# Three boundaries between the stages of a fused transformer kernel: the weight fold in halves, maxima in another place, stacks by TensorE

**Profile.** The page is one execution under the profiler, slowest core; times in us unless marked ns, Lnnn a source line. Parts: engine busy times, 40 slices in busy tenths (PEclk is TensorE's granted clock), DMA queues, the critical chain, the costliest instruction groups (busy, mean ns, idle before and its releaser), DMA issues.

```text
span 1153.3 us, 20027 instructions
## 1 busy us (share of the span) xinstructions
PE 953.8 (83%) x6292; PEld 638.8 (55%) x6324; DVE 868.8 (75%) x2224; ACT 581.5 (50%) x1034; POOL 561.2 (49%) x939
## 2 busy tenths in 40 slices
PE   5899999999999998867888887853981578788888
PEld 2477777777777776745454544422880335354435
DVE  2889987998699869996887989853114599887953
ACT  3367755775677564732454544541630145455551
POOL 2088738873787477841434343314606543443320
PEclk9999999999999998977998988955995599999999
DMA  5000000000000000263313131003312531313101
GB/s 149 1 1 1 1 1 1 0 0 0 1 0 0 0 20 1 58 124 124 79 41 89 31 99 58 10 10 29 73 46 58 134 79 42 99 32 90 42 1 37
DMA packets 60663, 47.99 MB, mean 42 GB/s; under 512 B 14332, under 2 KB 56992, under 8 KB 60576
## 3 DMA queue, kind: packets, MB, share of 16 engines
q1 hardware_dynamic: 57888, 42.40, 13.9%
q0 software_dynamic: 2688, 4.54, 2.5%
HBM read 33.70 MB, written 12.58 MB: 40 GB/s over the span
## 4 chain that ended last, share of the span: by engine, by line
PE 53%; DVE 28%; issue 7%; POOL 4%; DMA 3%; ACT 3%; SPq 2%; another core or an unknown queue 1%; DVEq 0%; ACTq 0%; POOLq 0%
PE work L947 9%; PE scores L985 7%; PE values L1007 7%; PE work L956 6%; DVE MX L1759 6%; PE values L1021 5%; PE scores L981 3%; PE work L1134 3%; DVE sums L1806 3%; PE values L1345 2%; PE scores L986 2%; DVE yT L1802 2%; DVE QS L1783 2%; DVE MX L1755 2%; DMA KS<-k_pieces 1%
## 5 line engine op out<-in xcount | busy, mean ns | idle before, releaser
L1501 ACT ACTIVATE PS<-scores 128x512 f32<-128x512 f32 x320 | 186.4, 599 | 175.0 <-PE scores L981 173.0
L840 POOL TENSOR_SCALAR_AFFINE_SELECT PS<-PS 128x256 f32<-128x256 f32 (+1 forms) x320 | 117.5, 375 | 246.3 <-ACT PS L1501 244.6
L832 POOL TENSOR_TENSOR PL<-full,PH 128x512 fp32r<-128x512 f32 x160 | 205.4, 1284 | 29.3 <-POOL full L820 28.8
L1759 DVE TENSOR_REDUCE MX<-work 128x1 f32<-128x512 f32 (+2 forms) x384 | 177.0, 505 | 43.4 <-PE work L958 42.8
L956 PE MATMUL work<-KS,QS 72*128 72x512 bf16 (+3 forms) x512 | 147.5, 331 | 38.0 <-DMA KS<-k_pieces 22.3
L1476 ACT ACTIVATE full<-scores 128x512 f32<-128x512 f32 x160 | 95.5, 597 | 108.2 <-PE scores L986 75.1
L981 PE MATMUL scores<-QS,KS 108*128 108x384 bf16 (+3 forms) x512 | 130.0, 317 | 21.1 <-ACT PS L1501 10.6
L1751 DVE CUSTOM_DVE_ANT_0 work<-work,causal 128x128 f32<-128x128 f32 (+3 forms) x256 | 120.1, 501 | 29.7 <-PE work L956 28.0
L820 POOL TENSOR_SCALAR_AFFINE_SELECT PH<-PH 128x256 fp32r<-128x256 f32 (+1 forms) x160 | 60.7, 380 | 140.9 <-ACT PH L1477 140.3
L1806 DVE RECIPROCAL sums<-sums 128x128 f32<-128x128 f32 x128 | 120.6, 943 | 0.0
L958 PE MATMUL work<-causal,identb 128*128 128x128 bf16 x512 | 104.8, 235 | 0.0
(11 more groups left out here) (213 smaller groups left out, 2054.1 us busy)
## 6 DMA issues: line engine op xcount, KB each, us to landing
QS<-q_pieces SPq DMA_DIRECT2D x96, 96.0 KB
KS<-k_pieces SPq DMA_DIRECT2D x96, 96.0 KB
k_pieces<-piece SPq DMA_DIRECT2D x40, 128.0 KB, 2.4
q_pieces<-piece SPq DMA_DIRECT2D x24, 128.0 KB, 2.4
W<-in_w SPq DMA_DIRECT2D x1, 2048.0 KB, 8.1
exp_out<-sums SPq DMA_DIRECT2D x8, 256.0 KB, 2.3
rows_home<-yT SPq DMA_DIRECT2D x4, 256.0 KB, 2.3
out<-X SPq DMA_DIRECT2D x4, 256.0 KB, 2.3
```

Of the source, the lines that this page charges most:

```text
L832: nc.gpsimd.tensor_tensor(PL[:, n % P_RING, :], full[:, n % FULL_RING, :], PH[:, n % P_RING, :].bitcast(F32), ALU.subtract).then_inc(s.low ...
L840: nc.gpsimd.affine_select(blocks, blocks, [[0, blocks.shape[1]], [1, P]], ALU.is_ge, nought, base=0, channel_multiplier=-1).then_inc(s.cau ...
L1501: nc.scalar.activation(PS[:, n % PS_RING, :], st[n % ST_BANKS][:, :], ACT.Exp, scale=HD_S ** -0.5).then_inc(s.probs.sem, 1)
L1759: last = v.tensor_reduce(MX[:, g % 2, i, h % GROUP:h % GROUP + 1], src[:, c:c + w], AX_X, ALU.max, negate=True)
```

**Old kernel.**

| what | value |
|---|---|
| median of 3 runs | 1156.86 us (1156.01 to 1164.57) |
| profiled execution: own time, span | 1155.11 us, 1153.3 us |
| busy share PE, DVE, ACT, POOL | 83%, 75%, 50%, 49% |
| chain that ended last | PE 53%, DVE 28%, issue 7%, POOL 4%, DMA 3%, ACT 3% |
| 16 folds on PE (first to last) | 9.05 to 13.92 us |
| DVE busy in tenths, slices of 28.8 us from 403.7 us on | 6 9 9 9 6 |
| POOL busy in 490 to 500 us, 500 to 510 us, 510 to 520 us | 9.09, 5.26, 0.00 us |
| last maximum of the first 15 of B on DVE ends | 523.73 us |
| granted PE clock in 510 to 520 us and in 870 to 900 us | 0.50 |
| bf16 products of 512 columns near 907 us, start to the next start | 0.42 us |

**Task.**

```python
x = x + attn1(layernorm(x))     # 16 heads of 64, keys and values through a latent of rank 128, causal
x = x + block(layernorm(x))     # block: h + attn2(LN(h)) with rotary positions, 16 heads of 8, causal,
                                # then a top-2 mixture of 8 experts (128 -> 512 -> 128) with capacity
x = x + attn3(layernorm(x))     # 16 heads of 8, causal
x = x + ffn(layernorm(x))       # silu(x @ gate) * (x @ up) @ down, weights dequantised from int32
```

**Patch.**

1. Prologue: the weights of the fold are loaded in two halves. Eight heads are folded first; the other eight folds (`m8` to `m15`) are names in the work ring, behind the first six queries. The waits for Wd, and for Wv and Wo, are apart, and the loads are in another order.
2. Last batch of the 1st attention (A2): the first 15 maxima of the 2nd attention and their turn are made at steps 25 to 39 of A2 and not behind it. Its layernorm, turn and operands start at steps 1, 7 and 10, before at 11, 17 and 20. The key stacks share their memory with the low parts of the queries (QL) and no more with the high parts (QH), and are read together with the query stacks. The waits for the experts' weights stand at their first use.
3. Start of the 3rd attention (C0): the stacks of the first four heads are made by TensorE, which multiplies the pieces by 0/1 matrices (`picks`, made by GpSimd), and copied out by ScalarE. The other three groups still go through memory.

```diff
-    names = ["hT", "lat"] + [f"q{h}" for h in range(FIRST_QUERIES)]
+    names = ["hT", "lat"] + [f"q{h}" for h in range(FIRST_QUERIES)] + [f"m{h}" for h in range(FIRST_FOLDS, HEADS)]
...
-SECOND_NORM_STEP, SECOND_TURN_STEP, SECOND_OPERAND_STEP = 11, 17, 20
+SECOND_NORM_STEP, SECOND_TURN_STEP, SECOND_OPERAND_STEP = 1, 7, 10
...
+    m, is_second = max_of(n)
     return (["hT"] * (n == SECOND_TURN_STEP)
-            + [x for x, later in ROTATED.items() if n == SECOND_OPERAND_STEP + later])
+            + [x for x, later in ROTATED.items() if n == SECOND_OPERAND_STEP + later]
+            + [f"max{m}"] * (is_second and n < ST_TILES) + ["turn0"] * (n == ST_TILES - 3))
...
-            [("QS", [P, HEADS, T], BF16), ("KS", [P, HEADS, T], BF16),
-             ("W1", [P, EXPERTS, FFN], F32), ("W2", [P, EXPERTS * FT, C], F32)],
+            [("QS", [P, HEADS, T], BF16), ("W1", [P, EXPERTS, FFN], F32),
+             ("KS", [P, HEADS, T], BF16), ("W2", [P, EXPERTS * FT, C], F32)],
...
+            folds(slice(0, FIRST_FOLDS // 2))
             for dst, src in ((identf[:, :], ident_d), (order[:, :, :], order_d), (spot[:, :], spot_d)):
                 sp.dma_start(dst, src).then_inc(loaded_const, 16)
+            sp.dma_start(Wd[:, :], w_down).then_inc(loaded_a, 16)
+            sp.wait_ge(loaded_fold, 16 * 2)
+            folds(slice(FIRST_FOLDS // 2, HEADS // 2))
+            sp.dma_start(Wv[:, :], w_upv).then_inc(loaded_values, 16)
             sp.dma_start(X[:, TILES:, :], tokens_in[:, TILES:, :]).then_inc(loaded_rest, 16)
...
                 sp.wait_ge(A2.scores.sem, A2.scores.at(0, PAIR_TILES * (g + 1)))
                 stack_queries(B0, g)
+                stack_keys(B0, g)
...
-            for g in range(GROUPS):
-                sp.wait_ge(A2.scores.sem, A2.scores.at(0, PAIR_TILES * (GROUPS + g + 1)))
-                stack_keys(B0, g)
...
             spill(C0, 0)
-            for g in range(GROUPS):
+            for g in range(1, GROUPS):
                 stack_queries(C0, g)
                 stack_keys(C0, g)
...
+            nc.gpsimd.memset(picks[:, :, :, :, :], 0.0).then_inc(picks_made, 1)
...
-            pe.wait_ge(fold_free, HEADS + WORK_BANKS)
-            pe.wait_ge(loaded_a, 16 * 3)
+            pe.wait_ge(fold_free, FIRST_FOLDS + WORK_BANKS)
             pe.wait_ge(loaded_const, 16 * CONSTS)
...
+                m, is_second = max_of(n)
+                if is_second and n < ST_TILES:
+                    stacked(B0, 0, groups_at(m))
+                    max_scores(B0, 0, f"max{m}", m, stacks)
+                if n == ST_TILES - 3:
+                    turn_max(B0, 0, "turn0", 1)
...
-            def second_maxima():
-                first_maxima(B0, stacks, lambda m: stacked(B0, 0, groups_at(m)))
+            def values_of_second():
                 small_values(B0, 0, BWv)
+                B0.work.wait_copied(pe, 0, "turn0")
...
-            pe.wait_ge(loaded_moe, 16 * 6)
             small_attention((B0, B1, B2), second_products, ROTATED, BWv, BWo, lambda: None, first_routing)
...
+                for w, of in enumerate(("queries", "keys")):
+                    pe.wait_ge(C0.split.sem, C0.split.at(0, w + 1))
+                    for h in range(GROUP):
+                        name = f"{of}{h}"
+                        C0.work.wait_free(pe, 0, name)
+                        for k in range(PIECES):
+                            last = pe.matmul(work[C0.work.bank(name)][0:STACK, :], picks[:, w, k, h, :], piece[:, w, k, :],
+                                             start=k == 0, stop=k == PIECES - 1)
+                        last.then_inc(C0.work.ready.sem, 1)
...
+                m, is_second = max_of(n)
+                if is_second and n < ST_TILES:
+                    row_maxima(B0, 0, f"max{m}", m)
+                if n == ST_TILES - 5:
+                    split_maxima(B0, 0, b_step, 0, "max")
+                if n == ST_TILES - 3:
+                    turned(B0, 0, "turn0", 0)
...
             attention(A2, 0, step, 1, before_second, None)
-            first_maxima(B0, b_step)
             A2.work.wait_ready(dve, 0, "out")
```

More of the change, by code:

```diff
@@ L195 @@
 FIRST_QUERIES = 2 * ((AHEAD - 1) // PAIR_TILES + 1)
+FIRST_FOLDS = HEADS // 2
 def first_order():
-    names = ["hT", "lat"] + [f"q{h}" for h in range(FIRST_QUERIES)]
+    names = ["hT", "lat"] + [f"q{h}" for h in range(FIRST_QUERIES)] + [f"m{h}" for h in range(FIRST_FOLDS, HEADS)]
     later = [f"q{h}" for h in range(FIRST_QUERIES, HEADS)] + [f"v{k}" for k in range(2 * TILES)]
@@ L208, in first_operands, with is_fold @@
 def first_operands():
-    return [name for name in first_order()[2:] if name[0] in "qv"]
+    return [name for name in first_order()[2:] if name[0] in "qv" or is_fold(name)]
+def is_fold(name):
+    return name[0] == "m" and name[1].isdigit()
 def max_of(n):
@@ L276 @@
 FIRST_MAXIMA = [f"max{m}" for m in range(FIRST_TURN)] + ["turn0"] + [f"max{m}" for m in range(FIRST_TURN, AHEAD)]
+FIRST_STACKS = [f"{w}{h}" for w in ("queries", "keys") for h in range(GROUP)]
 ROTATED = {"q": 0, "qr": 1, "k": 4, "kr": 5}
 PLAIN = {"q": 0, "k": 4}
-SECOND_NORM_STEP, SECOND_TURN_STEP, SECOND_OPERAND_STEP = 11, 17, 20
+SECOND_NORM_STEP, SECOND_TURN_STEP, SECOND_OPERAND_STEP = 1, 7, 10
 def nothing(n):
@@ L451, in program @@
             [("under_hidden", [P, FULL_RING * 512], F32), ("XE", [P, EXPERTS, TILES, C], F32)])
-        QH, QL, QS, KS, W1, W2, _, W1H, _, G = shared(
+        QH, QL, QS, W1, KS, W2, _, W1H, _, G = shared(
             [("QH", [P, HEADS, T], F32R), ("QL", [P, HEADS, T], F32R)],
-            [("QS", [P, HEADS, T], BF16), ("KS", [P, HEADS, T], BF16),
-             ("W1", [P, EXPERTS, FFN], F32), ("W2", [P, EXPERTS * FT, C], F32)],
-            [("under_stacks", [P, HEADS * T], F32), ("W1H", [P, EXPERTS, FFN], F32R)],
-            [("under_stacks_too", [P, HEADS * T], F32), ("G", [P, B, CHOICES, TILES, C], F32)])
-        VH, VL, VS, W1Lb, spots, iota, ids, over, number, inside, place, fits, base = shared(
+            [("QS", [P, HEADS, T], BF16), ("W1", [P, EXPERTS, FFN], F32),
+             ("KS", [P, HEADS, T], BF16), ("W2", [P, EXPERTS * FT, C], F32)],
+            [("under_stacks", [P, HEADS * T // 2], F32), ("W1H", [P, EXPERTS, FFN], F32R)],
+            [("under_stacks_too", [P, HEADS * T // 2], F32), ("G", [P, B, CHOICES, TILES, C], F32)])
+        VH, VL, VS, W1Lb, spots, iota, ids, over, number, inside, place, fits, base, picks = shared(
             [("VH", [P, TILES, HEADS, P], F32R), ("VL", [P, TILES, HEADS, HD_A], F32R)],
@@ L470, in program @@
              ("inside", [P, CHOICES, ROUTED], F32), ("place", [P, CHOICES, ROUTED], F32),
-             ("fits", [P, CHOICES, ROUTED], F32), ("base", [P, CHOICES, ROUTED], F32)])
+             ("fits", [P, CHOICES, ROUTED], F32), ("base", [P, CHOICES, ROUTED], F32),
+             ("picks", [P, 2, PIECES, GROUP, STACK], BF16)])
         M, Wv, latN, Wo, latH, latL, piece, cos, rot, sin, W1La, b2s, _, EH, EL, WfI, Wf, hTF = shared(
@@ L541, in program @@
         loaded_x, loaded_rest, loaded_fold = sem("loaded_x"), sem("loaded_rest"), sem("loaded_fold")
-        loaded_a, loaded_const = sem("loaded_a"), sem("loaded_const")
+        loaded_a, loaded_values, loaded_const = sem("loaded_a"), sem("loaded_values"), sem("loaded_const")
         loaded_tables, loaded_rot = sem("loaded_tables"), sem("loaded_rot")
@@ L553, in program @@
         w1_rounded, w1_low, w1_high = sem("w1_rounded"), sem("w1_low"), sem("w1_high")
-        loaded_b2, rows_stored = sem("loaded_b2"), sem("rows_stored")
+        loaded_b2, rows_stored, picks_made = sem("loaded_b2"), sem("rows_stored"), sem("picks_made")
         rows_in = [sem(f"rows_in{e}") for e in range(EXPERTS)]
@@ L602, in attention_phases, with small_phases @@
             return first, loop, last
-        def small_phases(tag, work, products, last_own, norms, steps, last_steps=0, early_steps=0):
+        def small_phases(tag, work, products, last_own, norms, steps, last_steps=0, early_steps=0, by_tensor=0):
             spills = 16 * (3 * PIECES - 1)
@@ L608, in small_phases @@
             starts = dict(probs=ST_BANKS, pv=PV_GROUPS, y=PV_BANKS)
-            stacks = {f"stack{g}": (16 * STACK_READS, 0) for g in range(GROUPS)}
+            stacks = {f"stack{g}": (16 * STACK_READS * (g >= by_tensor), 0) for g in range(GROUPS)}
             stage = Stage.first(tag, work, norms=norms, step=(steps + 3 - (early_steps > 0), 0), pieces=(1, 0), lead=(0, 0), piece=(0, 0), split=(2, 0), spilt=(spills, 0),
@@ L617, in small_phases @@
                 if b < B - 1:
-                    more = dict(step=steps - 6 + 3 * GROUPS + last_steps * (b > 0) + early_steps * (b < B - 2), pieces=GROUPS, lead=2, piece=4)
+                    more = dict(step=steps - 6 + 3 * GROUPS + last_steps * (b > 0) + early_steps * (b < B - 2), **{f"stack{g}": 16 * STACK_READS for g in range(GROUPS)}, pieces=GROUPS, lead=2, piece=4)
```

(85 more changed lines are left out.)

**Outcome.** The edit saved 2.5% of the run time.

The changed kernel takes 1131.57 us (median of 4 runs, 1129.71 to 1139.53), the kernel before in the same comparison 1158.81 us; the ratio, as the comparison estimates it from all its runs, is 0.9754, with a 95% interval of 0.9717 to 0.9791 (the two medians alone divide to 0.9765). The prediction was 1139 us, in a range of 1130 to 1150. The profiled execution took 1132.56 us with a span of 1130.8 us, 22.5 us less than the 1153.3 us before.

The account below looks back on a forecast made before the run. Three waits on the path to the end were taken as the bound: prologue 4.5 us, last batch of the 1st attention 10, start of the 3rd 4.5; 19 us, less one for ScalarE copies, gave 1139 us, range 1130 to 1150.

Parts of the forecast that it names:

- the three places of the gain: Prologue, last batch of the 1st attention, start of the 3rd attention: 4.5, 10 and 4.5 us to be saved.
- 19 less one for copies: Whole kernel: the three savings sum to 19 us, less one for copies on ScalarE.
- The prediction's 10 us: Last batch of the 1st attention: 6 us from VectorE without a gap, some 4 us from earlier layernorm and operands.
- The first, 4 us: Last batch of the 1st attention: layernorm and operands start ten steps earlier, where VectorE is 0.6 busy; some 4 us more.
- The second term, 6 us: Last batch of the 1st attention: divisions end at 523.7 without VectorE gaps, output 2 to 3 us later; 6 us saved.
- a term too many: Prologue: eight folds of 0.3 us, now behind the first queries, take 2.4 us of the gain back.
- 10.5 predicted: Prologue: with eight folds first and H ready at 10.2 us, transposes begin near 10.5, before at 17.33 us.
- The 2.4 us that the eight moved folds were to take back: Prologue: eight folds of 0.3 us behind the first queries cost 2.4 us, leaving 4.5 us gained.
- 4.5 were predicted: Start of the 3rd attention: maxima begin near 900 us instead of 904.30; 4.5 us saved.
- 24 products at 0.42 us: Start of the 3rd attention: TensorE makes the stacks by 24 products of 0.42 us, half beside the split of the keys.
- the second group's stacks land in time: Start of the 3rd attention: group 1's DMA, now first, lands when group 0's did, in time.

Follow-up runs that it names:

- the second comparison: The changed kernel itself, unedited, timed again beside the kernel with the output product ahead of the maxima, against the kernel before: 1142.61 us, ratio 0.9847.

**Why the prediction was right, and where its reasons were not.**

The time, 1131.57 us, lay within the range of 1130 to 1150, and so did the 1142.61 us of the second comparison; the direction was right, and the prediction named the three places of the gain. In one trace of each kernel the three parts sum to 22.8 us, where the prediction had 19 less one for copies: 5.4 where it had 4.5, 10.8 where it had 10, and 6.6 where it had 4.5. That each part came so near is in part luck, since in each of them misses cancel.

**The last batch of the 1st attention: the size right, the reasons not.** The main cause of the gain is that the first maxima of the 2nd attention lie inside the last batch of the 1st and cost little there. Moving them alone back behind the batch lengthened the stage from 116.4 (115.7 in another trace) to 125.3 us, of 127.2 before the change, and brought the time to 1145.99 us, 0.9885 of before.

The prediction's 10 us were two terms. The first, 4 us, was for layernorm and operands that start ten steps earlier, where VectorE was only 0.6 busy: so much less than the maxima's 11.8 us would the batch grow. It grew by 4.1 us, so 7.6 us were saved (the batch took 109.5 to 111.3 us in the four traces with the maxima inside, 106.4 to 110.9 us in the four without), but not by that: with the maxima behind the batch, the stage took 125.3 us with early steps and 125.8 with late ones. This term is the step that failed. VectorE's idle time in the batch stayed (10.7 us before, 10.1 after). The room was inside the busy time: the multiplies of the division, 0.29 us of work each, took 0.75 us in the mean because they waited for GpSimd's subtraction, each long one ending 0.15 us after one. With a maximum ahead of them they took 0.53 us in the mean, 7.0 us less over 32. The prediction held that the same work takes the same time; it does not where an engine waits for another inside its instructions. The rule for it is in the Trainium skill, on the page SBUF — State Buffer, section Who interferes with whom: a VectorE instruction with two SBUF inputs contends with a GpSimd instruction that reads SBUF, and a reduction never does. The trace agrees: the multiplies read two SBUF tensors and wait, while a maximum of 512 columns out of PSUM took 0.62 to 0.69 us beside a busy GpSimd and 0.68 to 0.69 us at an idle one.

The second term, 6 us, was for the output product: it would follow the divisions tile by tile and end 2 to 3 us behind them, where VectorE had idled 8.5 us before. It ended 5.4 us behind, so this gave 3.2 us: its 64 instructions take 8.75 us and began at 507.31 us, when the first token tile of the last pair was divided, and TensorE, with 2.2 us a tile, could not keep up with VectorE's 1.2. So the two terms were off by 3.6 and 2.8 us in opposite directions. That the output no longer stands behind the maxima gives nothing by itself: with the output first and the maxima behind it, the stage took 129.5 us, 4.5 of them from a longer batch, so about 125 without that, as with the old order. And the wait for the experts' weights, absent in all these kernels, explains nothing of it: the kernel with the maxima put back had no such wait either, and took 125.3 us.

**The prologue: a term too many.** The transposes began at 10.43 us (10.5 predicted). The 2.4 us that the eight moved folds were to take back did not come: from the transposes to the first maximum it is 12.24 us with them and 12.28 without. TensorE had stood idle for 1.67 us there before the first maximum, which the folds fill, and the products of the first six queries took 5.89 us instead of 6.96, which pays for the rest of the folds' 2.8 us. Of the 6.9 us gained at the first maximum, 5.4 are left at the third residual; with the prologue alone put back that residual came at 405.37 us, against 399.50 in the changed kernel and 404.88 before.

**The start of the 3rd attention: another wait ends last.** The first maximum comes 19.2 us after the experts' last weighted row, 27.3 before, so 8.1 us earlier where 4.5 were predicted. The prediction counted 24 products at 0.42 us, the low clock, 10.1 us. They took 6.64 us at a granted clock of 0.80 (872.70 to 879.40 us); it had been 0.50 in that place before the change. The first maximum then ran at the full clock (0.38 us for 512 columns, 0.61 before).

But that does not set the length of the stage. The prediction let the second group's stacks land in time, and they did not: they landed 13.2 us after the last piece was split (12.5 for the first group's before), and TensorE waited 3.90 us for them. In two other traces the 24 products took 8.3 us and the first maximum came 1.7 us later, that wait was 1.4 and 2.1 us, and the stage took 33.4 us all the same. So the path still goes through memory. What the stacks by TensorE save is that the first group's maxima are made while the second group's stacks are under way: after those landed it took 5.5 us to the first scores, where it was 12.8 us after the landing before, and 7.3 less the 0.7 us of the later landing are the 6.6 us. With the first stacks through memory again the stage took 40.2 us instead of 33.4.

**The rest of the measured difference is not the change's.** The two comparisons gave 0.9754 and 0.9847, that is 28.5 and 17.7 us (27.2 and 16.2 us between the medians); the three parts lie between. Two traces of the same changed kernel differ by 10.4 us in span, 4.2 of them in the stage of the 2nd attention and experts and 6.9 in the 3rd attention. The granted clock in the first 100 us of the latter was 0.98 in one and 0.90 in the other. TensorE's program there is the same in both, so the change does not explain it. The Trainium skill, page TensorE: Matmul & The Clock Gate, section What's actually happening, says that the same kernel measures a different number of matmuls at the low clock from run to run, and that the penalty of the ramp to the full clock is under 1% of a typical kernel span. That it varies for one program, the two traces bear out; their difference is 0.9% of the whole (10.4 of 1130.8 us) but 3% of the last stage. What picks one course or the other was not tested.

**What to carry to other kernels.**

Look inside the busy time of an engine before counting it as work: compare an instruction's mean with the same instruction where its neighbour is idle (here 0.75 against 0.29 us). Where VectorE waits in step with GpSimd, instructions that read PSUM can be put between, and of 11.8 us that VectorE spent on them behind the batch, only 4.1 came back as a longer batch. When a stage boundary drains one engine, put the next stage's first work inside the last batch of the stage before rather than change the order behind it. And where executions of one kernel differ by 10 us, judge a part of a change by the length of the stage that it touches, and in more than one trace: with the same program that length still varied by up to 2.3 us, and one batch by 4.5 us. Before pricing the work on a path, look which wait will end last once it is gone: here it was the next group's stacks, and 1.7 us more for the products ahead of it cost nothing.

**What was not expected of the hardware.**

- VectorE's multiplies of 128x128 elements ended 0.15 us after a GpSimd subtraction, again and again: 1.25 us instead of 0.29. A conversion of 128x16 elements (TENSOR_SCALAR, one tensor read) also took 1.26 us beside one, and 0.17 us alone.
- With the 24 products that replace a round trip through memory TensorE's clock came back sooner: 0.80 granted while they ran (0.64 in two other traces), and the first maxima behind them at full clock in all six traces, 0.38 us for 512 columns, where they took 0.61 and 0.59 us without the products. As soon as TensorE waited 3.90 us for the next stacks, the same product took 0.61 us again.
- The same stretch of program, from the first scores of the 3rd attention to the end, took 235.8 to 243.3 us in eight traces, mostly about 236, 239.6 or 243: steps rather than noise. The granted clock over that stretch goes along with it: 0.98 in the four shortest, 0.96 and 0.97 in the next two, 0.95 in the two longest.
